# First attention of a vision tower: per-head weights folded together, fp32 scores on four row groups

## What was changed

For the first attention, the query and key weights of each head are multiplied together once (14 x 14), and so are its value weights and its rows of the projection (14 x 192). The token rows are held four times, at partitions 0, 32, 64 and 96 (`pt`, `ptn` are now 128 wide), so that four heads lie on the four row groups of TensorE. `kq1` makes the folded keys of 12 heads; a score is then an fp32 product over the 14 rows of the normalised tokens. The maxima are turned in fp32 into three further rows of the token tile (`shifted1`), and the shifted scores are fp32 products over 17 rows. The values are the turned token rows themselves (`vt1`), the same for all heads. Each scores step now takes four PSUM banks, one for each row group. The pieces, the stacked tile and the trips through DRAM stay for the second attention alone. `Bm` and `Wproj` are loaded in longer rows and rearranged by ScalarE (`spaced_b`, `spaced_p`). The table of the order is new throughout, and so is the table of PSUM places.

```diff
-        "load0", "load1", "load2", "keep_high1", "stack_high1", "keep_middle1", "stack_middle1", "keep_low1",
-        "stack_low1", "keep_high2", ...
+        "load0", "load1", "load2", "keep_high2", "stack_high2", "keep_middle2", "stack_middle2", "keep_low2", "stack_low2",
...
-            "weights_c": [(nat_b[:, m, :].rearrange("p (e r) -> p e r", e=E), bm_src[m]) for m in range(6)],
-            "weights_d": [(nat_p[:, m, t, :, 0:DH], pr_src[m, :, t]) for m in range(2) for t in range(3)]
+            "weights_c": [(nat_b.rearrange("p e k r -> p e (k r)"), Bm.rearrange("e (p k) r -> p e (k r)", k=BK))],
+            "weights_d": [(nat_w, Wproj.rearrange("(m p) d -> p m d", p=GR))]
...
+            def raw_groups(i, step, tile, thirds):
+                (q0, q1), nk, pitch = ((0, T0), T0, T0) if tile == 0 else ((T0, T), T, SL)
+                rows, n = q1 - q0, len(thirds)
+                banks_of = by_group(step, i, rows)
+                for x, t in enumerate(thirds):
+                    for j in range(HG):
+                        pe.matmul(banks_of[:, j, pitch * x:pitch * x + nk], ptn[i % 2][RG * j:RG * j + NQ, q0:q1],
+                                  keys[i % 2][RG * j:RG * j + NQ, t, 0:nk], start=(x == 0), stop=False)
+                for j in range(HG):
+                    late = banks_of[:, j, 0:pitch * n].rearrange("p (t k) -> p t k", t=n)[:, :, q0:nk]
+                    ins = pe.matmul(late, ident_b[0:rows, 0:rows], causal[0:rows, 0:rows].unsqueeze(1).broadcast_to([rows, n, rows]),
+                                    start=False, stop=True)
+                ins.then_inc(pe_done, 1)
+            def shifted_groups(i, step, tile, thirds):
+                (k0, k1), pitch = ((0, T0), SL) if tile == 0 else ((T0, T), T1)
+                banks_of = by_group(step, i, k1 - k0)
+                for x, t in enumerate(thirds):
+                    for j in range(HG):
+                        rows = slice(RG * j, RG * j + NQ + HT)
+                        pe.matmul(banks_of[:, j, pitch * x:pitch * x + T - k0], keys[i % 2][rows, t, k0:k1], ptm[i % 2][rows, k0:T],
+                                  start=(x == 0), stop=False)
...
+                elif step == "fold_scores":
+                    claim(i, step, after=("sides", "masks"))
+                    pe.matmul(place(step, i)[0:2 * RG, 0:HT * 128], row_sel[:, 0:2 * RG], key_ones[:], start=True, stop=False)
+                    for t in range(HT):
+                        ins = pe.matmul(place(step, i)[0:2 * RG, 128 * t:128 * t + 128], k_side[:, t, :], qv_side[:, 0, t, :], ...
+                elif step == "kq1":
+                    for t, r in ((0, 0), (2, RG), (1, 0)):
+                        ins = pe.matmul(place("kq1", i)[:, SL * t:SL * t + T], w_scores[r:r + NQ, t, :], ptn[i % 2][r:r + NQ, 0:T],
+                                        start=True, stop=True)
+                elif step == "vt1":
+                    for t in range(2):
+                        ins = pe.transpose(place("vt1", i)[:, 16 * t:16 * t + NQ], ptn[i % 2][0:NQ, 128 * t:128 * t + 128], ident[0:NQ, 0:NQ])
+                elif step == "mx1_0":
+                    claim(i, "mx1_0", after=("keys1",))
+                    raw_groups(i, "mx1_0", 0, (0, 1, 2))
...
+                elif step == "shifted1":
+                    dve.wait_ge(pe_done, at(i, "mt1", before=("st1_0", "st1_1", "st1_2"), depth=2))
+                    dve.tensor_tensor(ptm[i % 2][:], ptn[i % 2][:, 0:T], place("mt1", i)[:, 0:T], ALU.add).then_inc(dve_done, 1)
```

More of the change, by code:

```diff
@@ new lines @@
+    "deviation_cols": (2741, 5008, 7141, 7503, 9661, 13076, 14085, 16493),
+    "spread": (2901, 5185, 7220, 7662, 10698, 13276, 15494, 16682),
+    "scaled": (2999, 5247, 7282, 7730, 10819, 13425, 15612, 16765),
[26 rows of a table added]
+    "hidden": (6601, 9199, 11923, 16584, 18891, 21241, 25267, 27356),
+    "stats": (6701, 9360, 11981, 16701, 18949, 21364, 25325, 27414),
+    "moments": (6894, 9486, 12052, 16979, 19111, 21786, 25585, 27576),
+    "token_var": (6958, 9680, 12086, 17025, 19236, 21820, 25794, 27610),
@@ new lines @@
+    "rsub": (7711, 10900, 13163, 18217, 20440, 23524, 26827, 28686),
+    "rexp": (7808, 10926, 13189, 18326, 20466, 23550, 26859, 28712),
+    "rsum": (7904, 11170, 13289, 18357, 20594, 23581, 26890, 28743),
+    "rinv": (8169, 11268, 13406, 18383, 20785, 23607, 26916, 28769),
+    "rprob": (8666, 11403, 14104, 18409, 20960, 23633, 26942, 28846),
+    "rtop": (8894, 11429, 14130, 18435, 21146, 23659, 26968, 28872),
+    "ridx": (9031, 11462, 14163, 18468, 21191, 23692, 27052, 28905),
+    "ridxf": (9077, 11508, 14209, 18565, 21249, 23738, 27190, 28951),
@@ new lines @@
+    "store": (18572, 20869, 23466, 27059, 28853, 31183, 32694, 34082),
+    "max_ones2": (503,),
+    "masks": (0,),
+    "weight_pads": (0,),
+    "pads": (219,),
+    "load_cen": (86,),
+    "load_wa": (210,),
+    "weights_a": (329,),
+    "weights_b": (686,),
+    "weights_c": (600,),
+    "weights_d": (1195,),
+    "centre": (1135,),
+    "cen_turn": (1229,),
+    "cen_turned": (1273,),
+    "cen_gram": (1305,),
+    "gram_rows": (1349,),
+    "fold": (1587,),
+    "folded": (1989,),
+    "side_turn": (2181,),
@@ L241 @@
+    "sides": (2239,),
+    "fold_scores": (2350,),
+    "fold_values": (2437,),
+    "scores_fold": (2460,),
+    "values_fold": (2562,),
+    "turn_q": (2976,),
+    "turned_q": (3134,),
+    "turn_k": (3269,),
+    "turned_k": (3427,),
+    "turn_v": (2766,),
+    "turned_v": (2924,),
+    "turn_b": (2211,),
+    "turned_b": (2341,),
+    "spaced_b": (2056,),
+    "spaced_p": (3611,),
+    "turn_p": (3827,),
+    "turned_p": (4046,),
+    "turn_r": (3507,),
+    "turned_r": (3663,),
 }
@@ L247 @@
 SLOTS = {
-    "pooled": (10, 10, 11, 10, 10, 11, 7, 7),
-    "gram": (10, 10, 11, 11, 6, 7, 4, 9),
-    "var": (11, 10, 11, 7, 10, 11, 8, 11),
-    "spread": (11, 10, 11, 10, 7, 9, 7, 11),
[15 rows of a table removed]
-    "route": (6, 11, 9, 11, 6, 9, 11, 11),
-    "hwt": (6, 8, 6, 7, 7, 9, 11, 8),
[17 rows of a table removed]
-    "cen_turn": (11,),
-    "cen_gram": (11,),
-    "fold": (0,),
-    "turn_q": (2,),
-    "turn_k": (0,),
-    "turn_v": (2,),
-    "turn_p": (0,),
-    "turn_r": (11,),
+    "pooled": (17, 17, 14, 16, 12, 12, 15, 12),
+    "gram": (17, 17, 14, 14, 12, 16, 17, 12),
+    "var": (17, 17, 17, 10, 10, 16, 15, 17),
+    "spread": (10, 17, 11, 14, 15, 17, 16, 17),
[4 rows of a table added]
+    "route": (17, 10, 16, 14, 17, 17, 12, 17),
+    "hwt": (17, 17, 17, 17, 17, 17, 12, 14),
[17 rows of a table added]
+    "cen_turn": (17,),
+    "cen_gram": (17,),
+    "fold": (20,),
+    "turn_q": (11,),
+    "turn_k": (11,),
+    "turn_v": (17,),
+    "turn_b": (21,),
+    "turn_p": (25,),
+    "turn_r": (10,),
[8 rows of a table added]
+    "side_turn": (10,),
+    "fold_scores": (10,),
+    "fold_values": (23,),
 }
@@ L320 @@
 N_DMAS = {"store": 2}
-for _n in "12":
+for _n in "2":
     for _p, _c in (("high", 5), ("middle", 3), ("low", 2)):
@@ L343 @@
          for engine, steps in STEPS.items()}
-VALUE = {job: n + 2 for jobs in ORDER.values() for n, job in enumerate(jobs)}
+LOADS = ("load0", "load1", "load2")
+VALUE = {job: n + 2 for jobs in ORDER.values() for n, job in enumerate(j for j in jobs if j[0] not in LOADS)}
 def at(i, *steps, before=(), depth=1):
@@ L376, in build @@
     KR = GR + 2 * QH
+    RG, HG = 32, 4
+    HT = H // HG
+    BK = 128 // RANK
+    BP = 3 * D // BK
     SL = 256
@@ L396, in sem, with by_group @@
             return ctx.enter_context(nc.semaphore(name))
-        pairs = [ctx.enter_context(nc.psum_tensor(f"banks{2 * n}_{2 * n + 1}", [128, 4 * SL], F32)) for n in range(N_PAIRS)]
+        psum = ctx.enter_context(nc.psum_tensor("banks", [128, 16 * SL], F32))
         def place(step, i):
-            slot = SLOTS[step][i]
-            if slot < N_PAIRS:
-                return pairs[slot][:, :]
-            bank = slot - N_PAIRS
-            return pairs[bank // 2][:, 2 * SL * (bank % 2):2 * SL * (bank % 2 + 1)]
+            count, bank = divmod(SLOTS[step][i], 10)
+            return psum[:, 2 * SL * bank:2 * SL * (bank + count)]
+        def by_group(step, i, parts=128):
+            return place(step, i)[0:parts, :].rearrange("p (j c) -> p j c", j=HG)
         def tiles(step, i, parts=128):
@@ L441, in build @@
         big = [sb(f"big{k}", [XP, XT, NP * NP]) for k in range(2)]
-        pt = [sb(f"pt{n}", [NQ, TP]) for n in range(PT_DEPTH)]
+        pt = [sb(f"pt{n}", [128, TP]) for n in range(PT_DEPTH)]
         prod = sb("prod", [C + 1, TP])
         tok_var = sb("tok_var", [128, 2])
-        rstd_tok = sb("rstd_tok", [128, 2, NQ])
-        ptn = [sb(f"ptn{k}", [NQ, TP]) for k in range(2)]
+        rstd_tok = sb("rstd_tok", [128, 2, HG, RG])
+        ptn = [sb(f"ptn{k}", [128, TP]) for k in range(2)]
+        ptm = [sb(f"ptm{k}", [128, T]) for k in range(2)]
+        keys = [sb(f"keys{k}", [128, HT, T]) for k in range(2)]
+        max_cols = sb("max_cols", [128, 2, HG, RG])
```

(173 more changed lines are left out.)

493 lines of the change are left out of this document (170 added, 323 removed), and 265 rows, old and new, of tables (PLAN, SLOTS, STEPS).

## The program it belongs to

```python
h = pool_16x16_and_project(x, channel_weights)       # (64, 196, 192): only 12 channel sums per patch
h = concatenate([cls_tok, h], axis=1)                # 197 tokens of 192
# first attention: 12 heads of 16, causal
qkv = layernorm(h) @ w_attn + b_attn
attn = softmax(where(causal, -inf, q @ k.T * 192 ** -0.5))
h = h + (attn @ v) @ w_proj + b_proj
# second attention: 12 heads of 16, not causal; qkv has a low-rank top-2-of-8 expert term
xf = layernorm(h)
probs = softmax(xf @ Wg.T + bg); combine = top-2 weights, else 0
delta = 2 * (einsum(((xf @ A + ba) * combine), Bm) + combine @ bb)
qkv = xf @ Wqkv.T + bqkv + delta
h = h + softmax(q @ k.T / 4) @ v @ Wproj.T + bproj
```

## Where the time went without the edit

| | before |
|---|---|
| three runs, median (us) | 378.4 |
| profiled execution, span (us) | 379.2 |
| TensorE busy | 303.9 us, 80%, 2734 matmul records |
| VectorE busy | 227.0 us, 60% |
| ScalarE busy | 188.8 us, 50% |
| GpSimd busy | 87.8 us, 23% |
| DMA | 44.37 MB in 35321 packets, 11456 of them under 512 B |
| chain that ended last | PE 46%, DMA 16%, ACT 12%, Sync queue 10%, DVE 6% |

### Its profile

One profiled execution on the slowest core, in us unless ns is written; L12 is line 12 of the kernel. 1 busy time (PEld: TensorE's weight loads), 2 busy tenths in 40 slices (PEclk: granted clock), 3 DMA queues, 4 the chain that ended last, 5 costly groups with the idle time before them and its releaser, 6 DMA issues.

```text
span 379.2 us, 7451 instructions; the slowest of 8 cores (362.1 to 379.2 us)
## 1 busy us (share of the span) xinstructions
PE 303.9 (80%) x2734; PEld 239.6 (63%) x2734; DVE 227.0 (60%) x500; ACT 188.8 (50%) x299; POOL 87.8 (23%) x104
## 2 busy tenths in 40 slices
PE   0137726398679899999999999999998899797864
PEld 0002515255557767878887888879787788576643
DVE  3552421372286774386985987768686767656822
ACT  6401203615124334627578486595866564557650
POOL 5116752543576511013020211000100102010000
PEclk9999999999995855999999999999999999999996
DMA  7999979969999621665735891870621701716000
GB/s 186 242 225 235 232 93 218 209 136 178 210 226 210 159 43 38 81 113 97 97 78 87 162 158 37 138 105 0 119 28 38 118 25 48 116 51 110 3 16 16
DMA packets 35321, 44.37 MB, mean 117 GB/s; under 512 B 11456, under 2 KB 32406, under 8 KB 35286
## 3 DMA queue, kind: packets, MB, share of 16 engines
q1 hardware_dynamic: 35286, 43.91, 59.4%
HBM read 35.42 MB, written 8.47 MB: 116 GB/s over the span
## 4 chain that ended last, share of the span: by engine, by line
PE 46%; DMA 16%; ACT 12%; SPq 10%; DVE 6%; issue 5%; POOL 3%; DVEq 0%; POOLq 0%
DMA xs<-in_x_dram 11%; SPq L592 8%; PE banks L1076 6%; PE banks L851 6%; PE banks L1159 6%; DMA kept<-pieces 4%; ACT stack L1171 4%; PE banks L962 3%; PE banks L824 3%; PE banks L1036 3%; PE banks L871 3%; PE banks L1074 3%; PE banks L874 2%; PE banks L1089 2%; POOL xs L730 2%
## 5 line engine op out<-in xcount | busy, mean ns | idle before, releaser
L824 PE MATMUL banks<-stack 104*128 104x197 bf16 (+2 forms) x384 | 49.6, 249 | 8.2 <-ACT stack L1171 4.5
L851 PE MATMUL banks<-stack 96*69 96x197 bf16 (+2 forms) x384 | 50.2, 256 | 2.2 <-DMA stack<-kept 0.6
L1374 DVE TENSOR_REDUCE part<-xs 112x14 f32<-112x896 f32 (+1 forms) x24 | 31.4, 1315 | 32.7 <-POOL xs L730 10.9
L824 PEld LDWEIGHTS banks<-stack 104*128 104x128 bf16 (+1 forms) x384 | 35.3, 112 | 14.6 <-ACT stack L1171 7.0
L851 PEld LDWEIGHTS banks<-stack 96*69 96x69 bf16 (+1 forms) x384 | 36.9, 113 | 11.4 <-issue 3.5
L1171 ACT ACTIVATE stack<-banks 8x788 bf16<-8x788 f32 x48 | 39.4, 821 | 7.9 <-PE banks L862 6.9
L740 POOL TENSOR_TENSOR pieces<-rest,pieces 128x591 bf16<-128x591 f32 x8 | 10.5, 1317 | 89.7 <-ACT pieces L1171 89.7
L827 PE MATMUL banks<-causal_t,ident_b 128*128 128x128 bf16 (+1 forms) x192 | 26.8, 228 | 0.0
L1171 ACT ACTIVATE pieces<-banks 128x591 bf16<-128x591 f32 x16 | 10.7, 667 | 32.0 <-PE banks L1089 15.4
L871 PE MATMUL banks<-p,va 128*32 128x197 f32 x384 | 24.8, 340 | 0.4 <-ACT p L1321 0.2
L1076 PE MATMUL banks<-wp,o_t 128*128 128x192 f32 x96 | 24.1, 396 | 0.0
(11 more groups left out here) (199 smaller groups left out, 721.6 us busy)
## 6 DMA issues: line engine op xcount, KB each, us to landing
xs<-in_x_dram SPq DMA_DIRECT2D x24, 784.0 KB, 13.0
stack<-kept SPq DMA_DIRECT2D x128, 73.9 KB, 4.7
kept<-pieces SPq DMA_DIRECT2D x48, 147.8 KB, 2.8
stack<-kept SPq DMA_DIRECT2D x32, 147.8 KB, 4.6
out_dram<-y SPq DMA_DIRECT2D x8, 96.0 KB
p<-in_L_ffn_Wqkv_dram SPq DMA_DIRECT2D x1, 432.0 KB
out_dram<-y SPq DMA_DIRECT2D x8, 51.8 KB
p<-in_L_attn_w_attn_dram SPq DMA_DIRECT2D x1, 288.0 KB
```

Source lines behind the costliest of these rows:

```text
L824: ins = pe.matmul(dst, key(i, n, h, KR)[:, k0:k1], query(i, n, h, KR)[:, queries:T], start=True, stop=(n == 1))
L851: ins = pe.matmul(bank[:, k, 0:nk], query(i, n, h, GR)[:, q0:q1], key(i, n, h, GR)[:, 0:nk], start=not first, stop=(not masked or (first a ...
L1374: return dve.tensor_reduce(part[i % 2][:, t, :], x_buffer(i, t)[:, 0:rows * IMG].rearrange("p (r j w) -> p j r w", r=rows, w=P), AX.XY, AL ...
```

## Forecast, written ahead of the run

Inputs were taken to bound the kernel up to 110 us, TensorE from 160 us. The terms summed as 378 - 15 - 7 - 10 + 12, about 358 us, with 330 to 390 us in 8 of 10 cases.

## On the chip

Change in run time: +6.5%.

The changed kernel takes 401.3 us (median of four runs, 399.97 to 402.54) against 378.8 us for the kernel before (373.55 to 383.16, four runs): 1.065 times as long, 95% interval 1.053 to 1.076. Times here are medians of all runs, while a ratio and its interval go by the runs alone in which no die was in the chip's slower state. The profiled execution spans 399.6 us on its slowest core (387.4 to 399.6 over the cores) against 379.2 (362.1 to 379.2).

The account below looks back on a forecast made before the run.

Parts of the forecast that it names:

- 12 to 18 us of the early idle time back: Input-bound stretch up to 110 us: less DRAM bounce, fewer small packets and copies return 12 to 18 us; 15 entered.
- 5 to 10 us from a shorter slow-clock stretch: TensorE at a mean granted clock of 0.69 for 35 us: a shorter such stretch saves 5 to 10 us; 7 entered.
- 5 to 12 us from fewer waits later: Later part of the kernel, after the early idle time: fewer waits save 5 to 12 us; 10 entered.
- term of 12 us more work for the dearer scores: First attention's scores on TensorE: 48 two-pass fp32 products per image replace bf16, 1.5 us more per image, 12 in all.
- strongest way to end slower: Scores: matmuls overlap, weight loads do not; 6 us more per image, 48 in all, ending near 394; slower overall 0.22.

## Afterwards

### Why the prediction was wrong

The forecast was 358 us (330 to 390) with faster at 0.60; the kernel took 401.3 us where 378.8 stood before. The main cause is TensorE's clock. Half of TensorE's busy time at its lower level, 1.2 GHz, is here called the loss, since the same work at 2.4 GHz would take about half as long. On the mean of eight cores the loss rose by 32.5 us (41.6 to 74.1), more than the 22.1 us by which the mean span grew. The change replaced score products over 96 and 104 rows by products over 14 and 17, and TensorE, though busier, was left at half clock longer (103.1 us busy of 109.3 at a granted 0.50 on one core, ahead of 143 us).

That the rows of the scores are at work in this was shown by adding nothing but zeros: score products over 32 rows instead of 14 and 17 brought the kernel from 401.3 to 387.8 us and the loss from 74.1 to 57.0. That is 17.1 of the 32.5 us. With three further small products (folded keys, sums of squares, the token rows' own part of the output) over 128 rows as well the kernel took 367.3 us and the loss was 31.6, with the same algorithm. These three had 13 or 14 rows in the kernel before too, where widening them took 11.6 us off the loss; why they cost the changed kernel 25 to 29 us was not shown.

- **"12 to 18 us of the early idle time back" held, and more.** Up to 150 us idle time fell from 47.8 to 22.9 us, 25 us less, as the bounce of the scores' pieces through DRAM and most small packets went (33.49 MB where 44.37 were moved). The engine filled that time with work at half clock, so that much of it was given away again: in the same 150 us the loss rose by 15 us.

- **"5 to 10 us from a shorter slow-clock stretch" is the step that failed.** The prediction gave no reason for it and counted it beside the idle time, as if a TensorE that is fed would get its clock sooner. The only slow stretch that it named was 35 us at a mean clock of 0.69. The trace of the kernel before had more to say: on its slowest core the 1.00 shown up to 105.6 us isn't a reading, since the first record comes there, and the same six passes took 2.33 us at 59 us and 1.26 us at 171; TensorE was at half for all but 13.7 of the first 153.3 us. After the change the time at half became longer, and 17 of the 32.5 us came behind 150 us, where the kernel before had lost 4.9 us in all. The Trainium skill, "TensorE: Matmul & The Clock Gate", section "What's actually happening", says that activity releases the throttle, which is set by how busy TensorE has been recently. The trace doesn't agree as far as busy time goes: 103.1 us busy of 109.3 at 0.50, and the same products with rows of zeros added got the full clock sooner. Nor did dense work beside the scores help: two products of 512 columns over 128 rows ahead of every score step left the loss at 75.4 us and the kernel took 425.3 us, while the same products over 14 rows raised the loss to 101.8 us and the time to 439.9 us. What decides the level from one moment to the next stays open.

- **"5 to 12 us from fewer waits later" had the wrong sign.** Idle time behind 150 us rose from 22.1 to 31.2 us. Early and late together idle time fell by 15.9 us, where the forecast took 15 and 10 off. Why the late part grew wasn't tried.

- **The term of 12 us more work for the dearer scores, at about 0.05 us a pass if the four row groups overlap, was right in kind and too large.** No run before had shown that pace. At full clock 16 passes of 197 columns took 0.83 us, 0.052 us each. Six lone passes of that length took 1.19 us in the kernel before, 0.198 us each, so four row groups gave a factor of 3.8. The Trainium skill, on the same page, section "Measured speedup vs the span model", gives 3.07 for four row tiles at 512 columns; this trace, at 197 columns, has more. TensorE's work, with its time at half clock counted half, rose by 5.5 us, and by 11.6 us between the two kernels with widened rows.

- **The strongest way to end slower was named wrongly, and its time came close by chance.** It was that the weight loads of the groups would not overlap, at 0.13 us a pass and 394 us in all. With 0.052 us a pass they do overlap; the 401.3 us came from the clock, which had been entered as a gain. Put together, the mean core had 25 us less early idle time, 9 us more of it later, 32.5 us more loss and 5.5 us more work, 22 us more in all.

Was the re-association then a good change, but for the clock? No: with the three small steps over 128 rows the kernel before gains as well and takes 366.0 us. The changed kernel takes 374.8 us with these steps widened and 367.3 with the scores widened too. Side by side the change buys 13.5 us of idle time for 11.6 us of work, and nothing is left.

What stays open: widening the three steps also ends an alternation between products over few rows and over all rows. The six projection passes behind one of them fell from 1.17 to 0.97 us at full clock, which makes 3.2 us in the whole kernel, so a little of what those steps gave isn't the clock's; and no run shows whether the alternation, rather than the rows, also lowered the clock. In the other direction, cutting the score products of the kernel before to 14 rows gave 494.3 us and a loss of 128.5 us, but also 40 us more work at full pace, so it prices both together. At full clock a pair of a score and a mask product took 0.35 us there, against 0.12 us over 96 and 69 rows. The Trainium skill, "TensorEngine Tiling (Array Packing)", section "Key Properties", says that changing the tiling mode drains TensorE. Both observations fit, and no run here changed the mode without the rows.

### What to carry to other kernels

When a change trades products over many rows for products over few, read the granted clock, not the busy share, and before giving it up fill the unused rows with zeros: here that took 34 us off (401.3 to 367.3) without a change to the algorithm. Then give the old kernel the same treatment before judging, since it gained 15 us (381.0 to 366.0) by it and the advantage vanished. Split busy time into work at full pace, loss to half pace and idle time, on each core; only that split showed that a 16 us gain of idle time lay under 32.5 us more loss.

### What the hardware showed unexpectedly

- A busy TensorE isn't given the higher level for being busy: 103.1 us busy of 109.3 at a granted 0.50, and later 10.2 of 10.2. In that case the clock fell right after 6.9 us (5.37 busy) of score products over 14 and 17 rows and their masks, and rose after `qk2` over 128 and 104 rows (from 199.9 us); in the 10.2 us themselves only 1.3 us went to products over 17 rows. Rows of zeros count as rows: the loss went from 74.1 to 57.0 and to 31.6 us as more of them were filled.
- The profile's clock of 1.00 ahead of a core's first clock record isn't a reading. Two cores with the same work in the same window showed 1.00 and 0.50, and on the core with 1.00 six passes took 2.22 us, against 1.17 us later. The slowest core had no record up to 139.6 us, so its mean clock of 0.931 looks better than that of a quicker core, 0.823.
- Products over 14 rows between products over 69 overlap far less than those over 96: at full clock a pair took 0.35 us against 0.12, and 0.51 us at half clock.
- Four row groups of fp32 products overlap almost fully: 0.052 us a pass of 197 columns at full clock, against 0.198 us alone.
